# Second half of a six-layer decoder: the order of calls on four engines

**Profile.** The page is one execution under the profiler, slowest core; times in us unless marked ns, Lnnn a source line. Parts: engine busy times, 40 slices in busy tenths (PEclk is TensorE's granted clock), DMA queues, the critical chain, the costliest instruction groups (busy, mean ns, idle before and its releaser), DMA issues.

```text
span 2606.1 us, 74548 instructions
## 1 busy us (share of the span) xinstructions
PE 2430.5 (93%) x32626; PEld 1570.3 (60%) x32626; DVE 1829.6 (70%) x4237; ACT 1354.8 (52%) x2355; POOL 559.5 (21%) x504
## 2 busy tenths in 40 slices
PE   7999999999999985899999999999999999999996
PEld 4666666666666653466566566566565565565654
DVE  4787778888878875566676676676676676676655
ACT  3555555555555542554555555555555555555552
POOL 1232222322322322221121122122122122122010
PEclk9999999999999996999999999999999999999998
DMA  2000000000000000000000000000000000000000
GB/s 75 10 10 14 10 10 10 11 10 10 10 10 14 10 34 21 5 2 10 1 10 10 1 10 10 2 10 10 2 10 10 2 10 9 2 10 9 2 5 10
DMA packets 29268, 28.25 MB, mean 11 GB/s; under 512 B 1288, under 2 KB 26128, under 8 KB 28560
## 3 DMA queue, kind: packets, MB, share of 16 engines
q1 hardware_dynamic: 28944, 23.47, 3.0%
HBM read 19.27 MB, written 4.19 MB: 9 GB/s over the span
## 4 chain that ended last, share of the span: by engine, by line
PE 67%; DVE 26%; ACT 4%; issue 2%; POOL 0%; DMA 0%; SPq 0%; DVEq 0%; POOLq 0%; ACTq 0%
PE pa L839 7%; PE pb L874 5%; PE pa L893 4%; PE pc L810 4%; PE pe L934 4%; PE pc L859 3%; PE pd L885 3%; PE pd L499 3%; PE pa L432 3%; PE pc L436 2%; PE pd L822 2%; PE pb L525 2%; PE pc L471 2%; PE pa L450 2%; PE pc L790 2%; DVE st L1942 2%
## 5 line engine op out<-in xcount | busy, mean ns | idle before, releaser
L1594 POOL TENSOR_TENSOR sq<-kt 128x512 f32<-128x512 f32 x128 | 133.4, 1042 | 666.1 <-ACT kt L1312 491.9
L1501 POOL TENSOR_TENSOR va<-va,small 128x1024 f32<-128x1024 f32 x64 | 121.9, 1904 | 574.4 <-DVE small L1679 574.4
L839 PE MATMUL pa<-wts,vblk 128*128 128x512 f32 x512 | 244.2, 599 | 0.0
L1960 DVE TENSOR_TENSOR st<-pc,small 128x1024 f32<-128x1024 f32 x128 | 155.8, 1217 | 74.5 <-PE pc L859 50.9
L1333 ACT ACTIVATE st<-st,small 128x1024 f32<-128x1024 f32 x128 | 146.7, 1146 | 116.0 <-DVE st L1960 116.0
L2015 DVE SCALAR_TENSOR_TENSOR y<-pe,small,y 128x128 f32<-128x128 f32 x420 | 147.2, 351 | 75.4 <-PE pe L934 62.6
L859 PEld LDWEIGHTS pc<-qt,kt 64*64 64x64 f32 x8192 | 131.1, 134 | 73.6 <-issue 46.4
L1327 ACT ACTIVATE va<-pa 128x1024 f32<-128x1024 f32 x128 | 129.8, 1014 | 67.5 <-PE pa L839 65.5
L874 PE MATMUL pb<-va,st 128*64 128x65 f32 x4096 | 151.6, 225 | 11.9 <-DVE sq L1971 11.4
L839 PEld LDWEIGHTS pa<-wts,vblk 128*128 128x128 f32 x512 | 93.0, 190 | 113.4 <-issue 98.0
L874 PEld LDWEIGHTS pb<-va,st 128*64 128x64 f32 x4096 | 134.2, 137 | 41.3 <-issue 18.9
(11 more groups left out here) (358 smaller groups left out, 5276.7 us busy)
## 6 DMA issues: line engine op xcount, KB each, us to landing
x_in<-x SPq DMA_DIRECT2D x16, 256.0 KB, 2.9
c_in<-ctx_t SPq DMA_DIRECT2D x16, 256.0 KB, 2.7
c_in<-ctx SPq DMA_DIRECT2D x16, 256.0 KB, 3.1
out<-zx SPq DMA_DIRECT2D x15, 256.0 KB, 2.4
wts<-weights_b SPq DMA_DIRECT2D x1, 2048.0 KB
wts<-weights_a SPq DMA_DIRECT2D x1, 1032.0 KB, 7.8
wts<-weights_a SPq DMA_DIRECT2D x1, 1024.0 KB, 9.5
wts<-weights_a SPq DMA_DIRECT2D x1, 961.0 KB
```

Source lines behind the costliest of these rows:

```text
L839: last = pe.matmul(pa[:, 512 * h:512 * h + 512], kvt[:, b, :], w("yv", 512 * h, 512 * h + 512), start=True, stop=True)
L1960: dve.tensor_tensor(st[:, b % 2, :].rearrange("p (e a n) -> p e a n", e=2, n=S), pc[:, :].rearrange("p (e a n) -> p e a n", e=2, n=S), by_ ...
```

**Starting point.**

| | before |
|---|---|
| time, median of 3 runs | 2612.11 us (2606.55 to 2612.18) |
| profiled execution: time, span | 2607.93 us, 2606.1 us |
| PE busy | 2430.5 us (93%) |
| DVE busy | 1829.6 us (70%) |
| ACT busy | 1354.8 us (52%) |
| POOL busy | 559.5 us (21%) |
| chain that ended last | PE 67%, DVE 26%, ACT 4%, issue 2% |
| mean granted TensorE clock | 0.983 of full speed |

**Reference program.**

```python
x = _layernorm(x + _L0_attn_ref(x, ...))                 # causal self attention, 16 heads of 64
x = _layernorm(x + _L0_xattn_ref(x, ctx, ctx, ...))      # cross attention, 16 heads of 8
x = _layernorm(x + _L0_ffn_ref(x, ...))                  # quantised product; needs a peak over all rows
x = _layernorm(x + _L1_attn_ref(x, ...))                 # one score matrix for 16 heads
x = _layernorm(x + _L1_xattn_ref(ctx, x, mask, ...))     # queries of x, keys and values of [ctx; x]
x = _layernorm(x + _L1_ffn_ref(x, ...))                  # 8 experts, the best 2 weighted
...
qn, kn = rmsnorm(q, qn_g) * scale, rmsnorm(k, kn_g)      # _L1_xattn_ref
attn = softmax(einsum('bhid,bhjd->bhij', qn, kn))
out = einsum('bhij,bhjd->bhid', attn, v) @ Wout + bout
...
logits = einsum('bsd,ed->bse', inputs, Wg)               # _L1_ffn_ref
topw, sel = top_k(logits, 2); topw = softmax(topw)
y = einsum('bsd,eod->bseo', inputs, We) + be             # then weighted by topw
```

**Modification.** The loops that place the calls of `pass_a` and `pass_b` are written out as straight lists on TensorE, ScalarE, GpSimd and VectorE. For `pass_a` the lists give the calls in the order of the loops. For `pass_b` they give another order; the calls, their instructions and nearly all waits are as before, and two pieces of VectorE's program become functions of their own (`context_stat`, `sum_x5`) so that they can be placed. TensorE's order in a full call, one line per stretch (k00 is key block 0 of the first half, v values, s scores, ex expert product):

The diff, with the loops that go away, the `pass_a` lists and most of ScalarE's list left out:

```diff
@@ -934,102 +973,145 @@  (TensorE, pass_b)
-for c in range(2):
-    for p in range(NP + 2):
...
+if m is not None:
+    keys(0, 0)
+    keys(0, 1)
+    queries(m, 1)
+    keys(0, 2)
+    turn_q(0)
+if f is not None:
+    turn_x5()
+if n is not None and m is not None:
+    turn_xn()
+if m is not None:
+    keys(0, 3)
+    queries(m, 2)
+    turn_q(1)
+    keys(0, 4)
+if f is not None:
+    gate()
+if m is not None:
+    keys(0, 5)
+    queries(m, 3)
+    key_sums(0, 0)
+    keys(0, 6)
+    turn_q(2)
+if n is not None:
+    quantised()
+if m is not None:
+    keys(0, 7)
+    turn_q(3)
+    key_sums(0, 1)
+    values_y(0)
+if f is not None:
+    turn_cw()
+if m is not None:
+    turn_sums(0)
+    scores_y(0)
+if f is not None:
+    expert_bias()
+if m is not None:
+    values_y(1)
+if n is not None:
+    turn_x3()
+if m is not None:
+    scores_y(1)
+if n is not None:
+    latents_1()
+if m is not None:
+    attend_y(0)
+if f is not None:
+    experts(0, lat_kept)
+if m is not None:
+    scores_y(2)
+    values_y(2)
+if n is not None:
+    values_1()
+if m is not None:
+    attend_y(1)
+if f is not None:
+    experts(1, v1_kept)
+if m is not None:
+    turn_z(0)
+    scores_y(3)
+    attend_y(2)
+if n is not None:
+    scores_1()
+if m is not None:
+    values_y(3)
+if f is not None:
+    experts(2, s1_shifted)
+if m is not None:
+    turn_z(1)
+    attend_y(3)
+if n is not None and m is None:
+    turn_cn()
+if m is not None:
+    turn_z(2)
+    keys(1, 0)
+    turn_z(3)
+if f is not None:
+    experts(3, None)
+if m is not None:
+    keys(1, 1)
+    keys(1, 2)
+if n is not None:
+    turn_p1()
+if m is not None:
+    keys(1, 3)
+    keys(1, 4)
+    key_sums(1, 0)
+    keys(1, 5)
+if f is not None:
+    experts(4, p1t_ready)
+if m is not None:
+    keys(1, 6)
+    keys(1, 7)
+if n is not None:
+    attend_1()
+if m is not None:
+    key_sums(1, 1)
+if f is not None:
+    experts(5, z1_kept)
+if m is not None:
+    values_y(4)
+if n is not None:
+    project_1()
+if m is not None:
+    scores_y(4)
+    turn_sums(1)
+    values_y(5)
+if f is not None:
+    experts(6, x4_summed)
+if m is not None:
+    scores_y(5)
+    attend_y(4)
+    values_y(6)
+if f is not None:
+    experts(7)
+if m is not None:
+    scores_y(6)
+    turn_z(4)
+    attend_y(5)
+    values_y(7)
+if n is not None:
+    turn_ln()
+if m is not None:
+    scores_y(7)
+    turn_z(5)
+    attend_y(6)
+    project_y(0)
+    attend_y(7)
+if n is not None and m is not None:
+    turn_cn()
+    turn_z(6)
+    project_y(1)
+    turn_z(7)
+    project_y(2)
+    project_y(3)
@@ -1350,90 +1451,118 @@  (ScalarE, pass_b)
...
+if f is not None:
+    root(f, x5_stat, lnv, mv, rstd, x5_rstd)
+if m is not None:
+    keep_k(0, 0)
+    query_square(m, 1)
+    keep_k(0, 1)
+    keep_q(0)
+    query_root(m, 1)
+    keep_k(0, 2)
+    keep_k(0, 3)
+if f is not None:
+    keep_x5t()
+if m is not None:
+    query_square(m, 2)
+    keep_q(1)
+    keep_k(0, 4)
+    query_root(m, 2)
+    query_square(m, 3)
+    keep_k(0, 5)
+    keep_k(0, 6)
+    query_root(m, 3)
+if f is not None:
+    gap()
+if m is not None:
+    keep_q(2)
+    keep_k(0, 7)
+    keep_q(3)
+    keep_sums(0)
+if n is not None:
+    root_n(x3_stat, x3_rstd)
...
@@ -1604,12 +1735,17 @@  (GpSimd, pass_b)
     ffn_input()
 if m is not None:
     residual_m()
-for c in range(2):
-    if m is not None:
-        for p in range(0, NP, 2):
-            square(c, p)
-    if n is not None and c == 0:
-        residual_n()
+    square(0, 0)
+    square(0, 2)
+    square(0, 4)
+    square(0, 6)
+    square(1, 0)
+    square(1, 2)
+    square(1, 4)
+if n is not None:
+    residual_n()
+if m is not None:
+    square(1, 6)
 if n is not None:
     place_latents()
 own.done()
@@ -2027,93 +2195,119 @@  (VectorE, pass_b)
...
+if f is not None:
+    norm_apply(f, x5, resx, mv, rstd, x5_rstd, x5_ready)
+if m is not None:
+    query_sum(m, 1)
+    keep_q(0)
+    scale_q(m, 1)
+if m is not None and n is not None:
+    quantise()
+if m is not None:
+    keep_q(1)
+    query_sum(m, 2)
+if f is not None:
+    top_gates()
+if m is not None:
+    scale_q(m, 2)
+    query_sum(m, 3)
+    keep_q(2)
+    scale_q(m, 3)
+if n is not None and m is None:
+    quantise()
+if f is not None:
+    gate_weights()
+if m is not None:
+    keep_q(3)
+if n is not None:
+    sum_x3()
+    norm_apply(n, x3, res, mvx, rstdx, x3_rstd, x3_ready)
+if m is not None:
+    key_mean(0)
+    scale_s(0)
+if f is not None:
+    sum_bias()
+if n is not None:
+    context_stat()
+if m is not None:
+    scale_s(1)
+    norm_z(0)
+if f is not None:
+    mix(0)
+if m is not None:
+    scale_s(2)
+if n is not None:
+    norm_apply(n, cn, c_in, mvx, rstdx, cn_rstd, cn_ready)
+if m is not None:
+    norm_z(1)
+if f is not None:
+    mix(1)
+if m is not None:
+    scale_s(3)
+if n is not None:
+    shift_1()
+if m is None and n is not None:
+    query_scale()
+if m is not None:
+    norm_z(2)
+if f is not None:
+    mix(2)
+if m is not None:
+    norm_z(3)
+if n is not None:
+    softmax_1()
+if f is not None:
+    mix(3)
+    mix(4)
+    mix(5)
+if n is not None:
+    sum_x4()
+if m is not None:
+    key_mean(1)
+    scale_s(4)
+if n is not None:
+    make_x4()
+if f is not None:
+    mix(6)
+if m is not None:
+    scale_s(5)
+    norm_z(4)
+if f is not None:
+    mix(7)
+if n is not None:
+    norm_apply(n, nrm, x4, mvx, rstdx, ln_rstd, ln_ready)
+if m is not None:
+    scale_s(6)
+    norm_z(5)
+if f is not None:
+    sum_x6()
+if m is not None:
+    scale_s(7)
+    norm_z(6)
+if f is not None:
+    make_x6()
+if m is not None:
+    norm_z(7)
+if n is not None:
+    query_sum(n, 0)
+if m is not None:
+    sum_x5()
```

More of the change, by code:

```diff
@@ L549, in project_x @@
                     last.then_inc(ox_made.sem, 1)
[L551 to L587, removed]
@@ new lines, in pass_a @@
+                if a is not None:
+                    queries_keys(0)
+                    queries_keys(1)
+                    queries_keys(2)
+                    queries_keys(3)
+                if x is not None:
+                    turn_x1()
+                if a is not None:
+                    queries_keys(4)
+                if x is not None:
+                    queries_x()
+                if a is not None:
+                    queries_keys(5)
+                    queries_keys(6)
+                if x is not None:
+                    scores_x(0)
@@ new lines, in pass_a @@
+                if a is not None:
+                    queries_keys(7)
+                    values(0)
+                if x is not None:
+                    turn_x(0)
+                if a is not None:
+                    scores(0)
+                if x is not None:
+                    scores_x(1)
+                    attend_x(0)
+                if a is not None:
+                    values(1)
+                    context_keys()
+                if x is not None:
+                    turn_x(1)
@@ new lines, in pass_a @@
+                if a is not None:
+                    scores(1)
+                if x is not None:
+                    scores_x(2)
+                if a is not None:
+                    attend(0)
+                if x is not None:
+                    attend_x(1)
+                if a is not None:
+                    values(2)
+                if x is not None:
+                    turn_x(2)
+                if a is not None:
+                    scores(2)
+                if x is not None:
+                    scores_x(3)
@@ new lines, in pass_a @@
+                if a is not None:
+                    attend(1)
+                if x is not None:
+                    attend_x(2)
+                if a is not None:
+                    project(0)
+                    values(3)
+                if x is not None:
+                    turn_x(3)
+                if a is not None:
+                    scores(3)
+                    attend(2)
+                if x is not None:
+                    attend_x(3)
+                if a is not None:
+                    project(1)
@@ L589, in _ @@
+                if x is not None:
+                    turn_zx()
+                if a is not None:
+                    context()
+                if x is not None:
+                    project_x()
+                if a is not None:
+                    attend(3)
+                    project(2)
+                if b is not None:
+                    turn_n()
+                if a is not None:
+                    project(3)
             pass_a(0, None, None)
@@ L1153, in root @@
                     act.activation(dst, log, ACT.Exp, scale=-0.5).then_inc(signal.sem, 1)
[L1155 to L1181, removed]
-                    if x is not None and t + 1 < TILES:
-                        exps_x(t + 1)
@@ L1184, in pass_a @@
-                if x is not None:
-                    root(x, r2_ready, "eps5", lnx, mvx, rstdx, rstd2)
+                if a is not None:
+                    keep_q(0)
+                    keep_q(1)
```

(182 more changed lines are left out.)

189 lines of the change are left out of this document (34 added, 155 removed).

**Effect.** Faster: a run takes 1.6% less time than it did.

The kernel after takes 2566.68 us (median of 4 runs, 2564.7 to 2570.46), the kernel before 2610.45 us (median of 4, 2606.55 to 2612.18). The ratio is 0.9838, with a 95% interval of 0.9822 to 0.9854: 43.8 us less, where 25 were forecast; the time lies just inside the range.

A forecast was written before the change was run, and what follows sets the result against it. TensorE was taken to set the second half's pace: 2.36 us of waits less some 0.6 us taken back, likeliest 1.75 us a call over 14 calls, about 25 us, giving 2587 us, range 2566 to 2613 us.

The forecast's parts named there:

- No instruction changes, so only idle time of TensorE can be won: Second half: matmuls are busy 93.3 of a steady call's 96.1 us, so only idle time between products can go.
- The query product covers the 1.28 us: At turn_q1, waiting for VectorE's scaled queries: the next block's query product, put in front, covers the 1.28 us wait.
- The 0.76 us go because the division comes ahead of the normalisation: Sequence 5's value product: its 0.76 us wait goes, as sequence 4's division now precedes a 1.11 us normalisation on VectorE.
- The 0.32 us at a key block: Key block waiting for ScalarE's copy: expert 3 and turning p1, now between key blocks, give ScalarE time, saving 0.32 us.
- 2.36 us of waits: Each steady second-half call: three visible TensorE idle times of 1.28, 0.76 and 0.32 us, all to be won.
- The term of 0.6 us: Taken back per call: tighter chain to turn_q3 after queries3 moves, and ScalarE's x5 root before its first key copy.
- The rival, that VectorE stalls TensorE in the last sequences: Last sequences: two stalls of some 1.7 us outweigh the 2.36 us, ending near 2627 us; chance of slower 0.10.

**Why the prediction was right about the sign and short on the size.**

**The main cause.** The kernel became faster because TensorE, which sets the pace of the second half, lost its waits for VectorE and ScalarE: from 37.0 us to 3.1 us over the 14 full calls, each of which went from 96.1 to 93.55 us with the same work. The order behind these waits was changed on several engines at once, and neither of the two swaps that were put alone, on one engine, into the kernel before won anything. With the third query block put ahead of the turning of the second on TensorE alone, the kernel before took 2609.05 us, ratio 0.9997 (0.9988 to 1.0007); with ScalarE's square of that block put ahead of its copy of the turned one as well, it took 2594.71 us, ratio 0.9951 (0.9934 to 0.9967). For the wait in the last sequences a swap on VectorE alone measured 0.9995, and matching moves on three engines 0.9961 (0.9948 to 0.9975). Undoing TensorE's swap alone in the kernel after cost about 15 us (ratio to before 0.9897 instead of 0.9838).

**"No instruction changes, so only idle time of TensorE can be won" was right.** Its busy time is 2427.5 us after and 2430.5 before; the stages of the trace add up to the 43.2 us by which the span shrank, and none of it lies in the first half.

**"The query product covers the 1.28 us" came true, but not for the reason given.** The prediction named the wait at the turning of query block 1 and its releaser, and took ready work put in front of it on TensorE to be enough. In the whole change the wait is gone; by itself the move won nothing. With TensorE's swap alone the 1.28 us became 0.24 us at the next query product and 1.10 us at the turning of block 3. Each engine works through its list in order: ScalarE stood idle for 1.22 us before a copy that was not yet ready, and for the last 0.9 us or so of that the finished query block, whose square stood next in its list, lay waiting. The page "PSUM — Partial Sum Buffer" of the Trainium skill, section "Engine vs sequencer instructions", says that the queues of ScalarE, VectorE and GpSimd are strict FIFO; the trace agrees. The late square made VectorE late in turn, and its small scaling of the next sums then ran beside a square on GpSimd and took 1.00 us instead of 0.17. By the rows, as an estimate, these 0.83 us are most of the 1.10. With the copy and the square exchanged on ScalarE as well, the scaling took 0.17 us and the turning of block 3 waited 0.22 us, as before. The prediction saw neither ScalarE's move, though it is in the change, nor the meeting with GpSimd; that the wait went all the same was luck as far as its reasoning goes.

**"The 0.76 us go because the division comes ahead of the normalisation" was incomplete in the same way.** This is the wait of TensorE for the divided results of sequence 4. That swap on VectorE alone gave 2607.51 us, ratio 0.9995 (0.9986 to 1.0004): 0.46 us of waiting came up at the turning of the normalised rows, whose bank still held expert 7. With the mixing of expert 7 also ahead of the normalisation, the turning of the normalised rows behind the values of sequence 7 on TensorE, and ScalarE's copy of those values ahead of a root, the kernel took 2599.97 us, ratio 0.9961 (0.9948 to 0.9975), and the call was 0.76 us shorter. Which of these moves the gain needs was not tried singly.

**The 0.32 us at a key block** (TensorE waiting for ScalarE's copy) were counted as covered by the product of expert 3 and the turning of p1, the attention weights of the fourth layer, between the key blocks. With p1 turned one block earlier (and the two swaps above, 2606.35 us in all, ratio 0.9994) the same 0.32 us stood two key blocks later. In the kernel after, expert 3 and the key sums stand between the key blocks too, and the wait is gone from all 14 calls. Which of these moves it needs was not tried alone.

**The size.** The forecast was 2.36 us of waits less 0.6 us taken back, 1.75 us in each of 14 calls. The 2.36 us were right: those three waits made 33.0 us over the 14 calls, and they are gone. The term of 0.6 us was the one mis-sized. It stood for a tighter chain to the turning of query block 3 and for ScalarE's root in front of a key copy, came from no row, and measured nothing: that turning waits 0.22 us before and after. So the 14 calls gave 36.8 us, not 25; of the 3.8 us beyond the three waits, 0.9 were a rarer wait before a score product, and the rest shows as no wait. The call ahead of them (3.2 us) and the last one (2.0 us) were not in the sum at all, although both had waits of the same kind in the trace of before. Nor was the end of the kernel (1.2 us), where TensorE came back to its full clock earlier; that is no wait that the order took away. With these the time came out at 2566.68 us, only 0.7 us above the lower end of the range, 2566 us; that it still lay inside is luck.

**The rival, that VectorE stalls TensorE in the last sequences, did not come true.** It was to cost 3.4 us a call, 1.7 through the making of x4 ahead of the mixing of expert 6 and 1.7 through the single projection left between the products of sequences 6 and 7. After the change expert 7, whose bank the mixing of expert 6 sets free, begins at 1676.58 us without a wait, and the product of sequence 7 begins at 1687.39 us, right behind that projection (1685.41 us, 2.05 us long with the modelled tail), with no wait. VectorE's busy share made it look like the limit; the run with moves on three engines shows that this stretch could be shortened without taking any work off VectorE.

**What stays open.** The two matched sets of moves, each put into the kernel before, shorten a full call by 1.0 and 0.76 us; added up, for they were not run in one kernel, that is 1.75 of the 2.55. By the timelines of TensorE the change gives 1.0 us up to the first values (22.60 to 21.58 us from the start of the call), 0.4 from there to key block 1 of the second half, 0.5 in the rest of those key blocks and 0.7 in the last sequences. The 0.4 and 0.5 us were not run by themselves. Nor was GpSimd's square moved by itself, so how much of TensorE's swap alone was eaten by the meeting of VectorE with that square rests on the rows alone.

**What to carry to other kernels.**

A wait that the profile shows on the pacing engine is a link of a chain through in-order lists on several engines. Before it is priced as a gain, follow the data of the call that is moved forward through each engine it passes: if on any of them a call stands in front that waits for what was just moved back, the time comes back one or two links later, and the counterpart has to be swapped there too. Ask also what each operation will run beside at its new time: a shift of half a microsecond put a tiny operation of VectorE beside a square on GpSimd, and that ate most of a gain. A single swap that measures nothing has not shown that a wait is worthless; here the same swap was worth 0 in one surrounding and 15 us in another.

**What the runs showed of the hardware.**

A tiny VectorE operation took six times its length beside GpSimd. With TensorE's swap alone, the 128x16 scaling of the query sums, 0.17 us in the same call of the kernel before, took 1.00 us (1641.72 to 1642.72 us); GpSimd's square of a key block ran just then:

```profile
1641.65 1.04 POOL L1594 TENSOR_TENSOR sq<-kt 128x512 f32<-128x512 f32 x1 [0.77 <-ACT kt L1312]
```

It began 0.07 us ahead of VectorE's operation and ended (1642.69) as that one did. The scaling takes 0.99 to 1.00 us in each of the 14 full calls of this run, and never more than 0.18 us in the full calls of the kernel before, of the kernel after and of the run with the swaps on both TensorE and ScalarE. The page "SBUF — State Buffer" of the Trainium skill, section "SBUF: two separate sides", says that the two engines share a pair of ports under an exclusive lock, held for a whole instruction by whichever starts first, and that a VectorE operation takes part when it runs in a 2-port mode or, against a GpSimd operation that reads SBUF, has two inputs there. The ends that coincide agree with the lock; in which mode this operation ran the trace does not show. So a change of order can also move such a collision onto the chain.

The end of the kernel, whose order of calls is the same, was 1.2 us shorter. In both kernels TensorE stands idle for 3.82 us and then runs the first set of four expert products at a granted clock of about 0.5 (1.2 GHz), in 3.76 and 3.63 us. The second set took 3.10 us at a mean granted clock of 0.58 before the change, and 1.88 us at 1.00 (2.4 GHz) after it. So the full clock came back one set of products earlier; why stays open.
